# Turning activations by transposing DMAs of f16 halves instead of float32 transposes on TensorE

**Profiler page.** The page is one execution under the profiler, slowest core; times in us unless marked ns, Lnnn a source line. Parts: engine busy times, 40 slices in busy tenths (PEclk is TensorE's granted clock), DMA queues, the critical chain, the costliest instruction groups (busy, mean ns, idle before and its releaser), DMA issues.

```text
span 887.7 us, 21669 instructions
## 1 busy us (share of the span) xinstructions
PE 808.9 (91%) x6857; PEld 662.8 (75%) x6858; DVE 609.6 (69%) x1634; ACT 502.4 (57%) x1111; POOL 286.2 (32%) x316
## 2 busy tenths in 40 slices
PE   2689999999999999567999999999999999999990
PEld 1347777767777777455788989999899899999980
DVE  7556888887979797896787555555565565556562
ACT  1444748484847475523667555565656565656561
POOL 3010010101010100062354455555555454545432
PEclk9889999999999999879999999999999999999995
DMA  4104142423233323501133333334342434353523
GB/s 184 48 31 166 61 160 75 146 84 137 85 137 91 149 69 118 169 3 50 28 52 73 68 49 51 73 50 119 46 115 48 114 47 119 48 119 43 121 25 89
DMA packets 47061, 76.74 MB, mean 86 GB/s; under 512 B 8257, under 2 KB 38721, under 8 KB 45825
## 3 DMA queue, kind: packets, MB, share of 16 engines
q1 hardware_dynamic: 32016, 55.07, 18.0%
q0 software_dynamic: 14976, 20.78, 14.8%
HBM read 48.70 MB, written 27.39 MB: 86 GB/s over the span
## 4 chain that ended last, share of the span: by engine, by line
PE 82%; DVE 11%; issue 2%; DMA 2%; ACT 2%; POOL 1%; ACTq 0%; DVEq 0%; POOLq 0%
PE ps L829 41%; PE ps L844 20%; PE ps L900 5%; PE ps L935 4%; PE ps L894 3%; PE ps L988 2%; PE ps L912 2%; PE ps L920 2%; PE ps L870 1%; DVE hf L1143 1%; PE ps L905 1%; DVE wdn L1440 1%; DMA acc_d<-ysb,gst 1%; PE ps L939 1%; DVE hT L1153 1%
## 5 line engine op out<-in xcount | busy, mean ns | idle before, releaser
L829 PE MATMUL ps<-xhl,wgu 128*128 128x256 f16 x3630 | 449.3, 274 | 7.5 <-DVE hf L1143 5.9
L829 PEld LDWEIGHTS ps<-xhl,wgu 128*128 (+1 forms) x3630 | 353.2, 98 | 59.3 <-issue 7.6
L1143 DVE SCALAR_TENSOR_TENSOR hf<-ps,sc,silu 128x256 f32<-128x256 f32 x330 | 159.4, 483 | 169.6 <-ACT silu L644 132.7
L844 PE MATMUL ps<-wdn,hT 128*128 (+1 forms) x1870 | 255.0, 274 | 1.1 <-DVE hT L1153 0.7
L644 ACT ACTIVATE silu<-ps,sc 128x256 f32<-128x256 f32 x275 | 130.1, 474 | 205.8 <-PE ps L829 205.5
L844 PEld LDWEIGHTS ps<-wdn,hT 128*128 128x128 f16 x1870 | 183.0, 98 | 24.3 <-issue 1.6
L593 POOL DMA_INDIRECT acc_d<-ysb,gst x78 | 125.6, 1611 | 44.5 <-POOL gst L589 30.9
L527 POOL TENSOR_TENSOR rstd<-ve,mhalf 128x4 f32<-128x4 f32 (+1 forms) x32 | 31.1, 973 | 317.7 <-DVE ve L1329 178.6
L658 ACT CAST hT<-hf 128x256 f16<-128x256 f32 x275 | 109.6, 399 | 20.8 <-DVE hf L1143 19.5
L1153 DVE TENSOR_TENSOR hT<-hf,hT 128x256 f16<-128x256 f32 x275 | 114.7, 417 | 1.7
L582 POOL DMA_INDIRECT attw<-xn_d,gst x78 | 79.6, 1020 | 44.5 <-POOL gst L578 32.6
(11 more groups left out here) (229 smaller groups left out, 806.6 us busy)
## 6 DMA issues: line engine op xcount, KB each, us to landing
wgu<-in_gu SPq DMA_DIRECT2D x8, 1408.0 KB, 6.2
att<-in_x SPq DMA_DIRECT2D x16, 512.0 KB, 5.0
wdn<-in_dn SPq DMA_DIRECT2D x8, 768.0 KB, 8.2
x_d<-att SPq DMA_DIRECT2D x8, 512.0 KB, 2.9
xn_d<-att SPq DMA_DIRECT2D x8, 512.0 KB, 3.0
acc_d<-ysb SPq DMA_DIRECT2D x16, 256.0 KB, 3.3
att<-x_d SPq DMA_DIRECT2D x8, 512.0 KB, 4.4
att<-acc_d SPq DMA_DIRECT2D x8, 512.0 KB, 4.5
```

Of the source, the lines that this page charges most:

```text
L829: ins = te.matmul(o, slot_gu(slot, hw, k, j), x(hx, k), start=(n == 0), stop=(n == len(TERMS) - 1))
L844: ins = te.matmul(y_bank(u, tt), h(hh), slot_dn(slot, c, hw), start=(c == 0 and n == 0 and tt == 0), stop=(c == FC - 1 and n == 1 and tt = ...
L1143: v.scalar_tensor_tensor(out=hf[lo:P, c % 2 * TW:(c % 2 + 1) * TW], in0=up, scalar=scale_of(slot, 1, lo, P), in1=silu[lo:P, c % 2 * TW:(c ...
```

**Timings so far.**

| | us |
|---|---|
| median of 3 runs (lowest to highest) | 890.43 (889.81 to 890.58) |
| the profiled execution | 889.43 |
| its span in the profile | 887.7 |
| PE busy | 808.9 (91%) |
| PE weight loads busy | 662.8 (75%) |
| VectorE (DVE) busy | 609.6 (69%) |
| ScalarE (ACT) busy | 502.4 (57%) |
| GpSimd (POOL) busy | 286.2 (32%) |

**Task.**

```python
def attn(x):                                   # 32 heads of 8
    q, k, v = split(x @ Wqkv.T + b)
    ctx = einsum('bhts,bshd->bthd', einsum('bthd,bshd->bhts', q, k), v)
    ctx = groupnorm(ctx, per head) * gn_w + gn_b
    return ctx @ out_w.T + out_b
def ffn(x):
    f = lambda gw, uw, dw: silu(x @ gw.T) * (x @ uw.T) @ dw.T
    comb = normalised top-2 weights of softmax(x @ gate_w.T)     # 8 columns
    return f(shared) + sum(f(expert e) * comb[:, e] for e in range(8))
x = x + layernorm(attn(layernorm(x)))
x = x + layernorm(ffn(layernorm(x)))
```

**Change tried.** Rows are split before they are turned: ScalarE writes the high f16 half of all four 128-row blocks and VectorE the low one, as rows (rows1, rows2), in one instruction each. SP then issues four transposing DMAs per batch and turn (128 rows x 512 f16 each), SBUF to SBUF. The stored rows xn2_d hold the two halves in the place of the float32 values, so a gathered tile is already split, and two transposing DMAs from SP turn it into xt16; the ScalarE and VectorE splits of the routed tiles go away, as do the PSUM banks of the turns. The turned mixture input has two buffers. rows1, rows2 and one of these lie in expert slot 7 of the weights until the routing begins. All SP transfers of the routed part are put in one order with the turns. The four lists of steps are new; turn1_out and xhl are no longer steps.

The core of the diff (removed semaphores, bank tables and the lists are left out):

```diff
-        xhl_v = xhl[:, :].rearrange("p (h k s) -> p h k s", h=2, k=KD)
+        spare = wgu[:, (E - 1) * SLOT_GU:E * SLOT_GU]
+        xhl_v = [a.rearrange("p (h k s) -> p h k s", h=2, k=KD) for a in (spare[:, 0:2 * KD * S], xhl[:, :])]
+        rows1 = wdn[:, (E - 1) * SLOT_DN:(E - 1) * SLOT_DN + 2 * NT * D].rearrange("p (t h d) -> p t h d", t=NT, h=2)
+        rows2 = spare[:, 2 * KD * S:2 * KD * S + 2 * NT * D].rearrange("p (t h d) -> p t h d", t=NT, h=2)
...
+            def turn1(b):
+                sp.wait_ge(rows1_made, b + 1)
+                if b > 0:
+                    use_done(sp, b - 2, KV_USES[NT - 1])
+                for t in range(NT):
+                    sp.dma_start_transpose(xq.rearrange("p h k s -> p (h k) s")[:, :, t * P:(t + 1) * P],
+                                           rows1[:, t].rearrange("p h d -> p (h d)")).then_inc(x1_turned, 16)
+
+            def turn2(b):
+                sp.wait_ge(rows2_made, b + 1)
+                if b > 1:
+                    sp.wait_ge(gu_done, 2 * FC * (b - 1))
+                for t in range(NT):
+                    sp.dma_start_transpose(xhl_v[b % 2].rearrange("p h k s -> p (h k) s")[:, :, t * P:(t + 1) * P],
+                                           rows2[:, t].rearrange("p h d -> p (h d)")).then_inc(x2_turned, 16)
+
             def batch(b):
 
-                if not isinstance(b, int) or b > 0:
-                    sp.wait_ge(xn2_stored, b * 16)
-                    use_done(sp, b - 1, TURN2 + 1)
+                if b > 0:
+                    sp.wait_ge(rows2_made, b)
                 sp.dma_start(xres, xf[bass.ds(b * S, S), :].rearrange("(t p) d -> p t d", p=P)).then_inc(xres_loaded, 16)
+                if b < B - 1:
+                    turn1(b + 1)
                 sp.wait_ge(x2_made, b + 1)
                 sp.dma_start(x2_d[bass.ds(b * S, S), :].rearrange("(t p) d -> p t d", p=P), xres).then_inc(x2_stored, 16)
                 if not isinstance(b, int) or b > 0:
                     store_shared(2 * b - 2)
-                sp.wait_ge(xn2_made, b + 1)
-                sp.dma_start(xn2_d[bass.ds(b * S, S), 0:D].rearrange("(t p) d -> p t d", p=P), xres).then_inc(xn2_stored, 16)
+                turn2(b)
+                sp.dma_start(xn2_d[bass.ds(b * S, S), 0:D].rearrange("(t p) d -> p t d", p=P),
+                             rows2.rearrange("p t h d -> p t (h d)").bitcast(F32)).then_inc(xn2_stored, 16)
...
+            turn1(0)
             use_done(sp, -1, STATE)
             load_x(1)
-            batch(0)
-            for b in range(1, B):
+            for b in range(B):
...
+            def turn_x(i):
+                r = i % 2
+                sp.wait_ge(xg_loaded[r], 16 * (i + 2 - r))
+                sp.wait_ge(gu_done, FC * (2 * B + max(i - 1, 0)))
+                for t in range(TT):
+                    sp.dma_start_transpose(xt16[:, r].rearrange("p h k s -> p (h k) s")[:, :, t * P:(t + 1) * P],
+                                           xg[:, r, t, 0:D].bitcast(F16)).then_inc(xt_turned[r], 16)
+
+            def load_mid(b):
                 if b > 0:
                     sp.wait_ge(out_stored, 16 * b)
                 sp.dma_start(x2_mid, batch_rows(x2_d, b)).then_inc(x2_loaded, 16)
                 sp.wait_ge(scattered, 16 * TT * DONE[b])
                 sp.dma_start(y_mid, batch_rows(acc_d, b)).then_inc(acc_loaded, 16)
-                if b == B - 2:
-                    sp.wait_ge(scattered, 16 * TT * NTILE)
-                    sp.dma_start(y_end, batch_rows(acc_d, B - 1)).then_inc(acc_end_loaded, 16)
+
+            def store_mid(b):
                 sp.wait_ge(out_made, b + 1)
                 sp.dma_start(batch_rows(of, b), x2_mid).then_inc(out_stored, 16)
+
+            for i in range(NTILE):
+                turn_x(i)
+                if i == E:
+                    sp.wait_ge(prep_lo, NSLOT * NG)
+                    sp.dma_start(x2_end, batch_rows(x2_d, B - 1)).then_inc(x2_end_loaded, 16)
+                b, n = divmod(i - E - GROUP, GROUP)
+                if b > 0 and n == 0:
+                    store_mid(b - 1)
+                if b >= 0 and n == 1:
+                    load_mid(b)
...
-                    pool.wait_ge(xg_turned, i - 1)
+                    pool.wait_ge(xt_turned[r], 16 * (i - r))
...
-                if kind == "turn1_out":
-                    for k in range(KD):
-                        use_done(act, b, TURN1 + k)
-                        a.activation(xq[:, 0, k, :], att_bank(TURN1 + k)[:, :], ACT.Copy, scale=X_SCALE).then_inc(xq_hi, 1)
+                if kind == "turn1":
+                    act.wait_ge(xn_made, b + 2)
+                    wait(act, x1_turned, 16 * NT * (b + 1))
+                    a.activation(rows1[:, :, 0, :], xn, ACT.Copy, scale=X_SCALE).then_inc(rows1_hi, 1)
...
-                if kind == "xhl":
-                    wait(act, gu_done, 2 * FC * b)
-                    for k in range(KD):
-                        use_done(act, b, TURN2 + k)
-                        a.activation(xhl_v[:, 0, k, :], att_bank(TURN2 + k)[:, :], ACT.Copy, scale=X_SCALE).then_inc(hi_x_made, 1)
+                if kind == "turn2":
+                    act.wait_ge(xn2_made, b + 1)
+                    wait(act, x2_turned, 16 * NT * b)
+                    wait(act, xn2_stored, 16 * b)
+                    a.activation(rows2[:, :, 0, :], xres, ACT.Copy, scale=X_SCALE).then_inc(rows2_hi, 1)
...
-            def turned_x(i, r):
-
-                act.wait_ge(xg_turned, i + 1)
-                a.activation(xt16[:, r, 0], xg_ps(r), ACT.Copy, scale=X_SCALE).then_inc(xt_hi, 1)
...
-                    gate_up(t, c, 0, lambda h, k: xhl_v[:, h, k, u * TW:(u + 1) * TW], xhl_made, b * KD)
+                    gate_up(t, c, 0, lambda h, k: xhl_v[t // 2 % 2][:, h, k, u * TW:(u + 1) * TW], x2_turned, 16 * NT * b)
...
-            def turn(b, n, rows, made, count):
-                pe.wait_ge(made, count)
-                for k in range(KD):
-                    bank_ready(pe, b, n + k)
-                    for t in range(NT):
-                        ins = te.transpose(att_bank(n + k)[:, t * P:(t + 1) * P], rows[:, t, k * P:(k + 1) * P], ident[:, :])
-                    ins.then_inc(att_done, 1)
...
-                    pe.wait_ge(xq_lo, KD * (b + 2))
+                    pe.wait_ge(x1_turned, 16 * NT * (b + 2))
...
-            def turn_x(i, r, first):
-
-                pe.wait_ge(xg_loaded[r], 16 * (i + 2 - r))
-                if not first:
-
-                    pe.wait_ge(xt_lo, i - 1)
-                for k in range(KD):
-                    for t in range(TT):
-                        ins = te.transpose(xg_ps(r)[:, k, t * P:(t + 1) * P], xg[:, r, t, k * P:(k + 1) * P], ident[:, :])
-                ins.then_inc(xg_turned, 1)
...
-                    gate_up(t, c, slot, lambda h, k: xt16[:, r, h, k, :], xt_lo, i + 1)
+                    gate_up(t, c, slot, lambda h, k: xt16[:, r, h, k, :], xt_turned[r], 16 * (i + 2 - r))
...
-                if kind == "turn1_out":
-                    for k in range(KD):
-                        dve.wait_ge(xq_hi, KD * (b + 1) + k + 1)
-                        v.scalar_tensor_tensor(out=xq[:, 1, k, :], in0=att_bank(TURN1 + k)[:, :], scalar=X_SCALE, in1=xq[:, 0, k, :],
-                                               op0=ALU.mult, op1=ALU.subtract).then_inc(xq_lo, 1)
+                if kind == "turn1":
+                    dve.wait_ge(rows1_hi, b + 2)
+                    v.scalar_tensor_tensor(out=rows1[:, :, 1, :], in0=xn, scalar=X_SCALE, in1=rows1[:, :, 0, :], op0=ALU.mult, op1=ALU.subtract).then_inc(rows1_made, 1)
...
-                if kind == "xhl":
-                    for k in range(KD):
-                        dve.wait_ge(hi_x_made, KD * b + k + 1)
-                        v.scalar_tensor_tensor(out=xhl_v[:, 1, k, :], in0=att_bank(TURN2 + k)[:, :], scalar=X_SCALE, in1=xhl_v[:, 0, k, :],
-                                               op0=ALU.mult, op1=ALU.subtract).then_inc(xhl_made, 1)
+                if kind == "turn2":
+                    dve.wait_ge(rows2_hi, b + 1)
+                    v.scalar_tensor_tensor(out=rows2[:, :, 1, :], in0=xres, scalar=X_SCALE, in1=rows2[:, :, 0, :], op0=ALU.mult, op1=ALU.subtract).then_inc(rows2_made, 1)
...
-            def turned_x(i, r):
-                dve.wait_ge(xt_hi, i + 1)
-                v.scalar_tensor_tensor(out=xt16[:, r, 1].rearrange("p k s -> p (k s)"), in0=ps[5 + r][:, :], scalar=X_SCALE,
-                                       in1=xt16[:, r, 0].rearrange("p k s -> p (k s)"), op0=ALU.mult, op1=ALU.subtract).then_inc(xt_lo, 1)
```

More of the change, by code:

```diff
@@ L38 @@
 NPRE = 7
-ORDER = [("ctx",), ("ctx_out",), ("G", 0), ("G", 1), ("channel_stats",), ("H", 0), ("group_mean",), ("H", 1), ("G", 2), ("group_var",),
[5 rows of a table removed]
[L47 to L56, removed]
@@ L58 @@
-FIRST_HALF = ("ln1_stats", "ln1_apply", "turn1", "turn1_out", "q", "q_out", "kv", "kv_out", "state", "state_out")
```

(102 more changed lines are left out.)

**After the run.** Change in run time: -0.33%.

| | before | after |
|---|---|---|
| median, us (7 runs each, lowest to highest) | 889.81 (888.42 to 890.58) | 886.23 (885.71 to 888.74) |
| ratio to before, 95% interval | | 0.9967 (0.9958 to 0.9976) |
| the profiled execution, us | 889.43 | 888.74 |
| its span, us | 887.7 | 887.0 |
| PE busy, us | 808.9 | 787.4 |

The change makes the kernel 0.33% faster, 3.6 us, where 23 us were forecast.

What follows compares the result with a forecast made beforehand. The prediction took TensorE to bound the kernel where the change acts: 890.4 - 23.4 (routed tiles) - 14.4 (attention) + 14 (turns in the open) = 866.6 us. It forecast 867 us, range 855 to 900 us.

Steps and rivals of the forecast that it cites:

- TensorE bounds the stretches in question: Between 150 and 210 us (attention) and 600 and 800 us (routed tiles) TensorE is always busy, so removing its work shortens the run.
- What the turns were worth on TensorE: Busy time removed from TensorE: 23.4 us in the 39 routed tiles, 17.7 us in attention's 16 turns, 14.4 of it counted.
- the attention's turns cost no waiting in the full steps: In attention steps where TensorE is full, 13 turns of 1.1 us each are saved, worth 14.4 us.
- the turns would stay hidden in the routed tiles: A routed tile's two transposing DMAs take some 5 us and have about one tile's time, 11.3 us, so they stay hidden.
- the rival of the prediction: Routed tiles: two 6 us DMAs outlast a 10.7 us tile; attention's four delay SP's loads; near 930 us; slower: chance 0.25.
- Its own term: Routed tiles: two transposing DMAs, 12 us, outlast a tile of 10.7 us, costing 39 times 1.3 us.
- The price of a turn in the open: Where TensorE has no filler, the new turn takes 5 to 7 us against some 3, giving back about 14 us.
- five places: Three turns of the start, the last batch's logits and the first gathered tile, together giving back about 14 us.

**Why the prediction was right in its direction and wrong in its size.**

- **That TensorE bounds the stretches in question was right.** It is busy 199.7 of 200 us in the routed tiles after the change as well. So the direction was right, but 867 us were forecast and 886.23 measured.
- **What the turns were worth on TensorE was mis-sized; this is the first step that failed.** The prediction took the busy time of the turns' groups as their price: 0.60 us for the four of a routed tile, 1.1 us for the eight of an attention turn, 37.8 us in all. Dividing such a group's busy time by its count, 150 ns, does not give what one adds: the group's busy time includes the tail of its last instruction (273 ns long), which overlaps with the next matmul. In the full stretch 1835 TensorE instructions took 200 us, 109 ns each, so four are worth 0.44 us, and all the turns counted 28.3 us. Measured from SiLU to SiLU over 29 tiles, a routed tile went from 11.36 to 10.94 us, 0.42 us; all of them won 15.6 us, not 23.4.
- **That the attention's turns cost no waiting in the full steps was the second step that failed.** There 14.4 us were forecast and 3.3 us came; at 109 ns, 13 turns of eight blocks are worth 11.3 us, so 3.1 us of the miss were the price and 8.0 us waiting and clock, which the prediction put at nothing in these steps but for the last batch's logits. With one transposing DMA in the place of four the same seven steps won 9.4 us, 6.1 more, so most of the 8.0 us was the time of the four: TensorE idle for 2.4 us and a granted clock of 0.99 between 92 and 330 us, where the kernel with one DMA showed 0.2 us and 1.00. The largest piece is one step, the fourth, with 44.8 us where the others of its kind took 41.4 to 42.2: TensorE stood 1.6 us for the turn ahead of the logits, and the granted clock was 0.79 between 250 and 258 us.
- **That the turns would stay hidden in the routed tiles was right**, and so the rival of the prediction (a transposing DMA holds the queue for 6 us, some 930 us in the end) did not come true. Its own term, 39 times 1.3 us on top of the forecast, gives 917 us; the rest stood on no row. SP spends 1.27 us on one; the attention's land 2.5 us after their issue, and the first gathered tile's two had landed 4.0 us after the first was begun. Of the routed tiles TensorE waited for the first alone, 5.8 us.
- **The price of a turn in the open was mis-sized too**, 14 us against 18.4. The prediction put 5 to 7 us against 3 us for the old way, so some 3 us each at five places, 14 us. One DMA was estimated well (1.5 to 3 us); four in a row on one queue, 6.5 us from the first issue to the product that reads the last, were not. Measured at the first turn: 10.1 us from the rows to the product that reads them, against 3.9; from the normalised rows of the first mixture input to the logits 8.8 against 2.8. The middle turn of the start added nothing, and the router with the first gathered tile gave back 4.1 us. The Trainium skill, VectorE: DVE Perf Modes, section The three transpose paths, gives 390 ns for a 128x128 block of bf16 on TensorE and 1309 ns by DMA. The direction agrees with this trace, where a DMA of four f16 blocks lands 2.5 us after its issue; the price on TensorE does not, as a float32 block adds 109 ns in a full stretch, and the measured price decides here.
- **The main cause of the measured outcome:** what the turns won, 18.9 us, was given back almost whole, 18.4 us, in the profiled executions. By the medians 3.6 us are left, as the profiled execution after the change is 2.5 us above its median. At the start two turns stand in the open. The first delays the product that reads it by 6.3 us. Behind the second the logits come 6.0 us later than before, and TensorE runs the next product at the lower clock, 1.8 us more; the start lost 14.3 us. The second 6.0 us are not the turn's alone: the other input of that next product, the attention's state (keys times values), was ready at 79.7 us, the moment at which the turn had landed. The router with the first gathered tile gave back 4.1 us.
- **The parts, run alone, bear this out.** With only the attention's rows turned by DMA, and the new order of steps, the kernel took 899.47 us, 1.15% slower than before, and was 13.4 us behind at the end of the start; with only the routed tiles turned by DMA it took 880.71 us, 0.94% faster, and lost nothing there. The two differences sum to +1.3 us and the whole change has -3.6 us; where the 5 us between them lie was not tried. (In the profiled executions, where that of the whole change is the slowest of its seven, the parts sum to +0.2 us against -0.7 us.) The new lists of steps as a whole are no part of the loss: with the old ones the change took 959.03 us, since TensorE then stood for the turns in every step.
- **How much of the start is the order of the other engines' work stays open.** With one DMA for each turn, 881.23 us, TensorE stood 5.6 us there for ScalarE's work on the keys and values. Another order of the start took 2.0 us from the stretch behind the first residual sum and lost 2.4 us ahead of it, and the time stayed as it was (882.51 us; 0.9921 of before against 0.9902, with intervals that overlap).

**What to carry to other kernels.**

Price a short group on a full engine by its number of instructions times the rate of the stretch, not by its busy time, which counts the pipeline's tail each time. A transfer that replaces work of a few microseconds pays where a whole tile's time lies between its issue and its use, as in the routed tiles; where the next product waits for it, count the issue of every DMA in the row, the landing of the last, and the clock that an idle TensorE loses. The Trainium skill, DMA: Bandwidth & Descriptors, section Rules for kernel authors, says to issue a DMA early and wait for it late so that its fixed cost overlaps; the routed tiles (10.94 us for each, with TensorE full) and the same change with the old lists of steps (83 us of TensorE's waits for the turns) show both sides of it. Turn by DMA only what has that slack: here the routed tiles alone were 8.8 us faster than before, more than the whole change. One DMA for each of the attention's turns in the place of four also made the whole change 8.1 us faster than before: its seven attention steps won 9.4 us and its start lost 12.1. A kernel that turns by one DMA in these steps and on TensorE at the start was not tried.

**What the runs showed of the hardware.**

- SP needs 1.19 to 2.3 us, median 1.27, for a transposing DMA of 128 x 512 f16, and starts the next only then; one of 128 x 2048 takes it 1.3 to 3.0 us, median 1.8. In the attention the first kind lands 2.5 us after its issue, the second 4.3 to 4.7 (medians).
- The DMA packets grew from 47,061 to 124,307, those under 512 B from 8,257 to 85,504, and the DMA engines' busy share between 600 and 800 us from 0.41 to 0.56; the routed tiles, at 10.94 us each with TensorE full, did not slow down for it.
- A float32 128x128 turn and an f16 matmul with 256 columns cost TensorE the same in a full stretch: four fewer of 104 instructions took 0.42 of 11.36 us.
